# Block numbers read four at a time ahead of use, and the first layer's bf16 one-hots made by ScalarE in groups

## The chip, the cores and the metric

The kernel runs on one core of one Trainium2 chip. The metric is the device time of one execution in microseconds (us); lower is better. Engines are named as the profile names them: PE is TensorE (PEld its weight loads), DVE is VectorE, ACT is ScalarE, POOL is GpSimd, SP is SyncE.

## The reference, cut to what matters

A graph of 3,125 nodes with 128 features and 53,125 edges, sorted by destination, goes through four graph blocks one after the other. Block 1 has three attention layers, block 2 has two, and both compute per edge

```python
h = (x @ W).reshape(N, H, C)
e = leaky_relu(al_s[src] + al_d[dst], 0.2)
ex = exp(e - segment_max(e, dst)[dst])
alpha = ex / (segment_sum(ex, dst)[dst] + 1e-16)
out = segment_sum(alpha[:, :, None] * h[src], dst) + b
```

with H heads of C columns: 4 x 64, 4 x 64 and 1 x 128 in block 1, 4 x 32 twice in block 2. Block 3 is an attention over edges whose messages also hold the edge features (a gelu of a sum, a softmax over each destination, a sum by destination). Block 4 sums messages by destination without a softmax. So there are seven passes over all edges.

## The kernel before, in words

**Tiles and blocks.** A setup part sorts the edges by destination block (25 blocks of 128 nodes) into 440 tiles of 128 edges, so that all edges of a tile go to one block. `blk` holds, on one partition of SBUF, the block number of each tile; an instruction that reads or writes the block's columns needs that number in a register of its engine.

**The seven passes.** Each goes over the same 440 tiles in 24 chunks: one of 8 tiles, 21 of 20, one of 8 and one of 4 (`SIZES`). Inside a chunk the work goes in groups q of four tiles; a chunk of 20 has five, q = 0 to 4. Five passes are `gat_edges`, called here layer 1 to layer 5 (tables `l0a`, `l0b`, `l0c`, `l1a`, `l1b`); then come `edge_attention` and `edge_sums`.

**Layer pass, by engine.** Every engine has an instruction list of its own, written in a fixed order; semaphores tie them.

- POOL issues one indirect DMA per tile (L837), which gathers 128 source rows into a ring of three chunks. From the fourth chunk on it waits until the tiles three chunks back have been summed.
- ACT makes the float one-hots O of each group that assign a tile's edges to the 128 nodes of its block: Abs of (iota minus local destination) per tile (L1031), then one Relu of 1 minus that for the group (L1035). It also moves small results from PSUM to SBUF (`keep_dst_terms` L1042, `keep_src_terms` L1050, `put` L1057 and L1058) and computes the exps (L740, L744).
- DVE weighs the gathered rows group by group (`weigh`, L891), adds each tile's sum from PSUM into the accumulator column block (`add`, L902), and runs the softmax of the next chunk between the groups: `scan_steps` at q = 0, `carry_steps` at q = 1, `shift_steps` (L724 to L733) at q = 3.
- PE does the segment sum of each tile (`segment_sum`, L994), and the small products: `row_ends`, `carries`, `weights` (L751), `rescale_factor` (L761 to L763), `dst_terms` (L970, the destination's attention terms of the chunk two ahead, chosen by block number), and at the start of a chunk `logits` (L983, L984) of the next one. `logits` of chunk c + 1 waits for the gathers of chunk c + 1, and stands in PE's list ahead of the segment sums of chunk c.

**Structure built in layer 1** (`build=True`). For the chunk two ahead layer 1 also makes bf16 one-hots Ob (`onehots`, L852, on DVE), has PE transpose them (`structure`, L949) and ACT store them (`store_odt`, L1068) as ODT; SP writes them to memory, and the later passes read them back. `onehots`, `structure` and `store_odt` stand together at q = 3. Behind the transposes PE forms the lines of local destinations (L954 to L957, after DVE's copy `ld4`, L856), from which DVE builds the masks of that chunk (`masks`, L863 to L884) at q = 4. Ob and its PSUM tile have two buffers each.

**Registers.** `block_values(eng, t0, n)` reads n block numbers from `blk` into registers of an engine, at most ten in one instruction (L644). DVE calls it at the start of every chunk for the whole chunk, in all seven passes. PE calls it inside `dst_terms` in the layers, and at the start of a chunk, for the chunk two ahead, in `edge_attention`. `share(c, q, n)` spreads the groups of chunk c over the n groups of the current one.

**Edge attention.** DVE adds the gathered rows to the edge rows at the start of a chunk (`row_sums`, L1146, for the chunk two ahead), makes the weighted one-hots (L1174), adds (L1186) and forms dot products (`dots`, L1157) of the chunk two ahead against PE's query-key products (`query_keys`, L1224). ACT does the gelus.

Of the kernel before, what the change touches and what calls it, by code (L numbers as in the profile page):

```python
# [9 lines left out]
ALU = mybir.AluOpType  # L10
# [60 lines left out]
def gnn(nc, T, out):  # L71
# [4 lines left out]
    with ctx:  # L76
# [699 lines left out]
        def gat_edges(table, C, Hn, own, build):  # L776
# [21 lines left out]

            def meta_here(eng, c):
                eng.wait_ge(meta_in[c % 4], 16 * (c // 4 + 1))  # L800
# [4 lines left out]
            with nc.Block() as block:  # L805
# [36 lines left out]
                def _(v):  # L842
                    def onehots(c):

                        meta_here(v, c)
                        for q in range(SIZES[c] // 4):
                            gq = T0[c] // 4 + q
                            if gq >= 2:
                                v.wait_ge(ot_done.h, ot_done.at(gq - 2))
                            for i in range(4):  # L850
                                t = T0[c] + 4 * q + i
                                ins = v.tensor_scalar(Ob[gq % 2][:, i, :], iota_b[:, :], e_ld[:, t:t + 1], None, ALU.is_equal)  # L852
                            ins.then_inc(ob_done.h, 1)
# [52 lines left out]
                    if build:  # L906
# [5 lines left out]
                        onehots(0)  # L912
                        masks(0)
                    for c in range(-1, NCH):
                        n = SIZES[c] // 4 if c >= 0 else 1
                        nxt, ahead = c + 1 < NCH, build and c + 2 < NCH
                        blocks = block_values(v, T0[c], SIZES[c]) if c >= 0 else []
                        for q in range(n):
                            if c >= 0:
                                if q == 0:  # L920
                                    weigh(c, 0)
                                    sm.rescale(v, c, blocks[0], C)
                                if q + 1 < n:
                                    weigh(c, q + 1)
                                for i in range(4):
                                    add(T0[c] + 4 * q + i, blocks[4 * q + i])
# [4 lines left out]
                            if ahead and q == at_group(0.6, n):  # L931
                                onehots(c + 2)
# [6 lines left out]
                def _(pe):  # L939
                    def structure(c):  # L940

                        K, R, t0 = SIZES[c], 4 * SIZES[c], T0[c]
                        for q in range(K // 4):
                            gq = t0 // 4 + q
# [5 lines left out]
                            ins.then_inc(ot_done.h, 1)  # L950
                        pe.wait_ge(ld_done.h, ld_done.at(c))
# [8 lines left out]
                    def dst_terms(c):  # L960

                        blocks = block_values(pe, T0[c], SIZES[c])
# [33 lines left out]

                    if build:
                        structure(0)
                    dst_terms(0)
                    for c in range(-1, NCH):  # L1000
# [4 lines left out]
                        for q in range(n):  # L1005
                            if c >= 0:
                                for i in range(4):
                                    segment_sum(c, 4 * q + i)
                            if nxt and q == at_group(0.2, n):
# [3 lines left out]
                            if build and ahead and q == at_group(0.6, n):  # L1013
                                structure(c + 2)
# [7 lines left out]
                def _(a):  # L1022
# [37 lines left out]
                    def store_odt(c):  # L1060

                        for q in range(SIZES[c] // 4):
# [8 lines left out]
                    if build:  # L1071
                        store_odt(0)
                    keep_dst_terms(0)
                    onehot_group(0)
                    for c in range(-1, NCH):
# [4 lines left out]
                        for q in range(n):  # L1080
# [4 lines left out]
                            if build and ahead and q == at_group(0.6, n):  # L1085
                                store_odt(c + 2)
# [7 lines left out]
        def edge_attention(table):  # L1094
# [20 lines left out]
            with nc.Block() as block:  # L1115
# [21 lines left out]
                def _(v):  # L1137
# [49 lines left out]

                    for c in range(-2, NCH):
                        n = SIZES[c] // 4 if c >= 0 else 1
                        nxt, ahead = 0 <= c + 1 < NCH, c + 2 < NCH  # L1190
                        blocks = block_values(v, T0[c], SIZES[c]) if c >= 0 else []
# [3 lines left out]
                        for q in range(n):  # L1195
                            if c >= 0:
                                if q == 0:
                                    weighted_onehots(c, 0)
                                    sm.rescale(v, c, blocks[0], D)
                                if q + 1 < n:  # L1200
                                    weighted_onehots(c, q + 1)
                                for i in range(4):
# [472 lines left out]
```

## Time and profile before

| what | value |
|---|---|
| median of three runs | 6050.89 us (6048.63 to 6054.69) |
| profiled execution, its own time | 6049.0 us |
| its span, first to last instruction | 6047.2 us |
| PE, DVE, ACT, POOL busy, share of the span | 58%, 58%, 28%, 59% |
| mean granted TensorE clock | 0.638 of full |

The shares are means over passes that have different limits, so the profile is read pass by pass. Times inside rows count from the first instruction. A timeline row gives the start, the length, the engine, the line, the tiles, how many instructions were merged, and in brackets how long the engine had been idle just before and which work ended that idle time; "issue" there means that nothing the profile shows was waited for. Rows of register loads are marked with a q behind the engine's name and are not counted as busy.

### The profile page before, as it was taken

How to read it: one execution, taken by the hardware profiler on the slowest of the kernel's cores; microseconds unless marked ns; L12 is line 12 of the kernel's file. 1: busy time of each engine (PE TensorE's matmuls, PEld its weight loads, DVE VectorE, ACT ScalarE, POOL GpSimd, SP SyncE). 2: the span in 40 equal slices, each digit the busy share in tenths (PEclk: the TensorE clock that was granted, in tenths of full speed). 3: DMA queues.
4: the chain of work that ended last, by engine and by line, in shares of the span. 5: the costliest groups of instructions: out<-in, count | busy, mean ns of one | idle time of the engine just before them, and what ended most of it. 6: DMA issues, size and time to landing. Idle time of an engine off the chain costs nothing. (4 is left out here: it accounts for less than half of the span.)

```text
span 6047.2 us, 76036 instructions
## 1 busy us (share of the span) xinstructions
PE 3524.0 (58%) x19314; PEld 2831.5 (47%) x19314; DVE 3482.8 (58%) x11578; ACT 1674.6 (28%) x4443; POOL 3557.3 (59%) x3547
## 2 busy tenths in 40 slices
PE   5887267777447775366635666466634655534443
PEld 5877245555335453355524555355533544523333
DVE  8666467777746667355554545344464777753334
ACT  1222134343223333244423444244421222210000
POOL 0777475555267773477717775577704766307773
PEclk9877666666667776566555655555555566655555
DMA  5333243333044441222222222222212333201112
GB/s 220 114 106 105 69 121 96 97 89 82 7 125 123 121 115 24 68 78 76 75 35 75 79 79 49 73 78 78 72 21 91 114 111 113 60 19 53 53 53 39
DMA packets 297189, 492.35 MB, mean 81 GB/s; under 512 B 117381, under 2 KB 202706, under 8 KB 291523
## 3 DMA queue, kind: packets, MB, share of 16 engines
q0 software_dynamic: 125952, 291.63, 19.0%
q1 hardware_dynamic: 170819, 195.85, 10.0%
q8 instruction: 176, 2.88, 0.2%
q14 instruction: 242, 1.98, 0.1%
HBM read 398.47 MB, written 88.83 MB: 81 GB/s over the span
## 5 line engine op out<-in xcount | busy, mean ns | idle before, releaser
L994 PE MATMUL bank<-ring,O 128*128 128x264 f32 (+2 forms) x4400 | 1379.1, 473 | 449.7 <-DVE acc L902 413.0
L994 PEld LDWEIGHTS bank<-ring,O 128*128 128x128 f32 x4400 | 1009.1, 287 | 735.8 <-DVE acc L902 546.6
L902 DVE TENSOR_TENSOR acc<-acc,bank 128x264 f32 (+2 forms) x2200 | 758.5, 345 | 985.5 <-PE bank L994 781.5
L891 DVE TENSOR_TENSOR ring<-ring 128x512 f32<-128x512 f32 (+1 forms) x550 | 491.1, 893 | 354.3 <-issue 340.9
L1031 ACT ACTIVATE Otmp<-iota_f,meta 128x128 bf16<-128x128 f32 x2200 | 694.6, 386 | 0.0
L837 POOL DMA_INDIRECT ring<-table_l0a,meta x440 | 457.1, 1039 | 369.2 <-PE bank L994 183.7
L1132 POOL DMA_INDIRECT ring<-table_l,meta x440 | 422.9, 961 | 412.6 <-POOLq L1357 194.6
L1305 POOL DMA_INDIRECT ring<-table_l,meta x440 | 416.1, 946 | 321.5 <-ACTq L1298 187.7
L837 POOL DMA_INDIRECT ring<-table_l0b,meta x440 | 464.7, 1056 | 236.1 <-issue 120.6
L837 POOL DMA_INDIRECT ring<-table_l1a,meta x440 | 440.1, 1000 | 256.4 <-issue 123.1
L837 POOL DMA_INDIRECT ring<-table_l1b,meta x440 | 442.2, 1005 | 223.1 <-issue 124.3
L259 POOL DMA_INDIRECT sorted_edges<-rec,dest x416 | 405.8, 975 | 260.4 <-DVE dest L334 134.0
L837 POOL DMA_INDIRECT ring<-table_l0c,meta x440 | 427.2, 971 | 194.5 <-issue 124.0
L970 PE MATMUL bank<-Vp,ODT 128*128 x2200 | 287.8, 188 | 310.1 <-issue 226.9
L1342 PE MATMUL bank<-ring,O 128*128 128x128 f32 x880 | 243.4, 446 | 330.3 <-DMA ring<-table_l,meta 306.6
L1035 ACT ACTIVATE O<-Otmp,ones 128x512 f32<-128x512 bf16 x550 | 396.7, 721 | 70.7 <-PE bank L994 53.5
L970 PEld LDWEIGHTS bank<-Vp,ODT 128*128 128x128 bf16 x2200 | 226.2, 104 | 371.7 <-issue 322.1
L1342 PEld LDWEIGHTS bank<-ring,O 128*128 128x128 f32 x880 | 200.5, 300 | 373.1 <-DMA ring<-table_l,meta 313.5
L1242 PE MATMUL bank<-ring,O 128*128 128x129 f32 x880 | 234.4, 421 | 240.8 <-DVE O L1174 156.9
L983 PE MATMUL bank<-ident,adE 128*80 128x128 f32 (+3 forms) x720 | 179.3, 421 | 320.4 <-ACT asE L1050 309.8
L719 ACT ACTIVATE cdT<-bank 80x2 f32<-80x2 f32 (+3 forms) x144 | 23.8, 165 | 1185.1 <-PE bank L712 1185.1
L560 ACT ACTIVATE ring<-bank 128x128 f32<-128x128 f32 (+1 forms) x275 | 81.3, 298 | 881.6 <-PE bank L541 881.2
(294 smaller groups left out, 6831.3 us busy)
## 6 DMA issues: line engine op xcount, KB each, us to landing
ODT<-dst_onehots SPq DMA_DIRECT2D x105, 640.0 KB, 4.0
sorted_edges<-padt SPq DMA_DIRECT2D x20, 1452.0 KB, 30.3
ring<-sorted_edges SPq DMA_DIRECT2D x21, 1320.0 KB, 5.9
evr<-in_edge_attr SPq DMA_DIRECT2D x51, 512.0 KB
ring<-table_l,meta POOLq DMA_INDIRECT x880
dst_onehots<-ODT SPq DMA_DIRECT2D x21, 640.0 KB, 3.7
ring<-table_l0a,meta POOLq DMA_INDIRECT x440
ring<-table_l0b,meta POOLq DMA_INDIRECT x440
```

The costliest lines, as they stand in the source:

```text
L259: g.indirect_dma_start(out=rec_d[:, :], out_offset=bass.IndirectOffsetOnAxis(ap=dest[:, c:c + 1], axis=0), in_=rec[k % 3][:, i, :], in_off ...
L837: g.indirect_dma_start(out=ring[:, slot(c, i), 0:RW], out_offset=None, in_=table, in_offset=bass.IndirectOffsetOnAxis(ap=meta[:, T0[c] + i ...
L891: v.tensor_tensor(x[:, :, :, 0:C], x[:, :, :, 0:C], x[:, :, :, C:W1].to_broadcast([P, 4, Hn, C]), ALU.mult).then_inc(hx_done.h, 1)
L902: v.tensor_tensor(a, a, psS[t % 3][:, 0:WS], ALU.add).then_inc(ac_done.h, 1)
L970: ins = pe.matmul(psA[c % 2][:, i * NP:(i + 1) * NP], ODT[c % 2][:, i, :], Vp[:, ds(blocks[i], 1), 0:NP].rearrange("p a q -> p (a q)"), st ...
L994: pe.matmul(psS[t % 3][:, 0:WS], O[gq % 3][:, i % 4, :], ring[:, slot(c, i), 0:WS], start=True, stop=True).then_inc(sg_done.h, 1)
L1031: ins = a.activation(tmp[:, i, :], iota_f[:, :], ACT.Abs, scale=-1.0, bias=e_ld[:, t + i:t + i + 1])
L1035: a.activation(O[gq % 3][:, :, :], tmp[:, :, :], ACT.Relu, scale=-1.0, bias=ones[:, 0:1]).then_inc(o_done.h, 1)
L1132: g.indirect_dma_start(out=G2[:, gslot(c, i), :], out_offset=None, in_=table, in_offset=bass.IndirectOffsetOnAxis(ap=meta[:, T0[c] + i, 0: ...
L1242: pe.matmul(psS[t % 3][:, 0:D + 1], O[t // 4 % 3][:, i % 4, :], R2[:, slot(c, i), 0:D + 1], start=True, stop=True).then_inc(sg_done.h, 1)
L1305: g.indirect_dma_start(out=ring[:, slot(c, i), 0:D], out_offset=None, in_=table, in_offset=bass.IndirectOffsetOnAxis(ap=meta[:, T0[c] + i, ...
L1342: pe.matmul(psS[t % 3][:, 0:D], O[t // 4 % 3][:, i % 4, :], ring[:, slot(c, i), 0:D], start=True, stop=True).then_inc(sg_done.h, 1)
```

## The change

It has two parts, made together.

**Block numbers.** A small class keeps the loaded registers by group; `fetch` reads four, `take` hands them out.

```diff
+        class BlockValues:
+            def __init__(self, eng):
+                self.eng, self.kept = eng, {}
+            def fetch(self, gq):
+                if gq < NT // 4:
+                    self.kept[gq] = block_values(self.eng, 4 * gq, 4)
+            def take(self, gq):
+                return self.kept.pop(gq)
...
-                        blocks = block_values(v, T0[c], SIZES[c]) if c >= 0 else []
                         for q in range(n):
                             if c >= 0:
+                                blocks = values.take(T0[c] // 4 + q)
                                 if q == 0:
                                     weigh(c, 0)
                                     sm.rescale(v, c, blocks[0], C)
                                 if q + 1 < n:
                                     weigh(c, q + 1)
+                                values.fetch(T0[c] // 4 + q + 1)
                                 for i in range(4):
-                                    add(T0[c] + 4 * q + i, blocks[4 * q + i])
+                                    add(T0[c] + 4 * q + i, blocks[i])
```

DVE does this in all seven passes (in edge attention behind `weighted_onehots` of the next group, in the edge sums behind its one-hots). On PE the layers fetch the group for the chunk two ahead behind the segment sums of each group, and `dst_terms` takes them all:

```diff
                                 for i in range(4):
                                     segment_sum(c, 4 * q + i)
+                            if ahead:
+                                for x in share(c + 2, q, n):
+                                    values.fetch(T0[c + 2] // 4 + x)
```

In edge attention PE fetches the next group at the head of each `query_keys`, ahead of its twelve matmuls.

**One-hots of layer 1.** DVE keeps only the copy `ld4`, now at the last group; ACT makes Ob, one group ahead of its own store, and the groups are spread over the chunk:

```diff
-                            if ahead and q == at_group(0.6, n):
-                                onehots(c + 2)
+                            if ahead and q == n - 1:
+                                ld_copy(c + 2)
...
-                            if build and ahead and q == at_group(0.6, n):
-                                structure(c + 2)
+                            if build and ahead:
+                                transposes(c + 2, share(c + 2, q, n))
+                            if build and ahead and q == n - 1:
+                                lines(c + 2)
                             if nxt and q == at_group(0.8, n):
                                 sm.weights(pe, c + 1)
                                 sm.rescale_factor(pe, c + 1)
...
+                    def build_odt(c, groups):
+                        for q in groups:
+                            if q == 0:
+                                meta_here(a, c)
+                                bf16_onehots(T0[c] // 4)
+                            if q + 1 < SIZES[c] // 4:
+                                bf16_onehots(T0[c] // 4 + q + 1)
+                            store_odt(c, q)
+                    def bf16_onehots(gq):
+                        if gq >= 2:
+                            a.wait_ge(ot_done.h, ot_done.at(gq - 2))
+                        for i in range(4):
+                            t = 4 * gq + i
+                            ins = a.activation(Ob[gq % 2][:, i, :], iota_f[:, :], ACT.Abs, scale=-1.0, bias=e_ld[:, t:t + 1])
+                        alink(a, ins)
+                        a.activation(Ob[gq % 2][:, :, :], Ob[gq % 2][:, :, :], ACT.Relu, scale=-1.0, bias=ones[:, 0:1]).then_inc(ob_done.h, 1)
```

In PE's list at q = 4 the order is then: segment sums, transposes, `lines`, `weights`, `rescale_factor`, `dst_terms`. In DVE's list at q = 4: adds, `ld_copy`, `masks`. In ACT's list `build_odt` stands behind the float one-hots of the next group (and at q = 2 behind `keep_carries`) and ahead of the exps and of `put`.

## Rows read from the trace of the kernel before

**Rows 1.** Page, costliest groups: count, busy us, mean ns, idle before, releasers.

```profile
L891 DVE TENSOR_TENSOR ring<-ring 128x512 f32<-128x512 f32 (+1 forms) x550 | 491.1, 893 | 354.3 <-issue 340.9
L837 POOL DMA_INDIRECT ring<-table_l0a,meta x440 | 457.1, 1039 | 369.2 <-PE bank L994 183.7 <-issue 117.9 <-DMA meta<-sorted_edges 67.6
L837 POOL DMA_INDIRECT ring<-table_l0b,meta x440 | 464.7, 1056 | 236.1 <-issue 120.6 <-POOLq L1364 76.5 <-PE bank L994 39.0
L837 POOL DMA_INDIRECT ring<-table_l0c,meta x440 | 427.2, 971 | 194.5 <-issue 124.0 <-POOLq L1364 60.7 <-PE bank L994 9.8
```

**Rows 2.** Gathers of layer 3: duration ns min, median, max; first and last start.

```profile
L837 POOL DMA_INDIRECT ring<-table_l0c,meta x440: 940/944/1710, 2479.0 to 3039.0; - x147
```

**Rows 3.** Rescale L774, once a chunk: layers 1, 2 and edge attention, chunks 1 on.

```profile
L774 DVE TENSOR_TENSOR acc<-acc,bank x21: 417/419/421, 815.3 to 1529.4; 128x260 f32 x21
...
L774 DVE TENSOR_TENSOR acc<-acc,bank x21: 418/420/422, 1752.3 to 2335.3; 128x260 f32 x21
...
L774 DVE TENSOR_TENSOR acc<-acc,bank x22: 276/278/286, 4690.3 to 5310.1; 128x129 f32 x22
```

**Rows 4.** Register loads on DVE: four numbers alone, then the two loads of twenty.

```profile
L644 DVEq TENSOR_LOAD <-blk x1: 346/346/346, 1570.0 to 1570.0; - x1
...
L644 DVEq TENSOR_LOAD <-blk x2: 1068/1685/2302, 1135.0 to 1136.1; - x2
```

**Rows 5.** Timeline of one chunk of layer 1, rows of PE and DVE.

```profile
1103.60 6.06 PE L994 MATMUL bank<-ring,O 128*128 128x264 f32 x14 [1.40 <-issue]
...
1122.49 3.80 DVE L852 TENSOR_SCALAR Ob<-iota_b,meta 128x128 bf16<-128x128 bf16 x20
...
1123.28 1.26 PE L949 MATMUL bank<-identb,Ob 128*128 128x128 bf16 x8 [1.40 <-DVE Ob L852]
...
1126.03 0.30 DVE L856 COPY ld<-meta 128x80 f32<-128x80 f32 x1
...
1127.16 0.25 PE L957 MATMUL bank<-meta,ident 128*1 128x21 f32 x2
...
1130.30 0.23 PE L751 MATMUL bank<-ident,pT 80*128 80x80 f32 x1
...
1131.00 0.36 PE L763 MATMUL bank<-fac,oh 1*128 1x8 f32 x2
1131.24 0.28 DVE L863 COPY neT<-bank 80x128 f32<-80x128 f32 x1
...
1133.81 2.60 PE L970 MATMUL bank<-Vp,ODT 128*128 x20 [2.44 <-issue]
...
1134.67 0.23 DVE L884 TENSOR_TENSOR GB<-cmF,sgr 1x76 bf16<-1x76 f32 x1
...
1138.48 1.23 DVE L891 TENSOR_TENSOR ring<-ring 128x1024 f32<-128x1024 f32 x1 [3.58 <-issue]
1138.48 0.64 PE L984 MATMUL bank<-ident,asE 128*80 128x128 f32 x2
...
1139.81 5.04 PE L994 MATMUL bank<-ring,O 128*128 128x264 f32 x14 [0.69 <-issue]
```

**Rows 6.** ACT's timeline in the same chunk: one-hots of one group, one store.

```profile
1118.17 1.28 ACT L1031 ACTIVATE Otmp<-iota_f,meta 128x128 bf16<-128x128 f32 x4
1119.48 0.72 ACT L1035 ACTIVATE O<-Otmp,ones 128x512 f32<-128x512 bf16 x1
...
1126.99 0.60 ACT L1068 ACTIVATE ODT<-bank 128x512 bf16<-128x512 bf16 x1 [0.38 <-PE bank L949]
```

**Rows 7.** Timeline of layer 2, end of one chunk.

```profile
2014.26 2.66 PE L970 MATMUL bank<-Vp,ODT 128*128 x20 [2.62 <-issue]
...
2014.95 1.22 DVE L891 TENSOR_TENSOR ring<-ring 128x1024 f32<-128x1024 f32 x1 [3.05 <-issue]
```

**Rows 8.** Timeline of layer 3, start of one chunk.

```profile
2925.28 0.24 ACT L1050 ACTIVATE asE<-ring 128x20 f32<-128x20 f32 x1 [3.99 <-DMA ring<-table_l0c,meta]
```

**Rows 9.** Timeline of edge attention, start of one chunk.

```profile
4900.28 0.69 DVE L1146 TENSOR_TENSOR ring<-ring 128x512 f32<-128x512 f32 x1 [3.29 <-issue]
...
4904.56 2.18 PE L1242 MATMUL bank<-ring,O 128*128 128x129 f32 x8 [7.14 <-DVE O L1174]
```

More of the change, by code:

```diff
@@ L797, in gat_edges, with share @@
             last_group = lambda c: T0[c + 1] // 4 - 1
+            def share(c, q, n):
+                m = SIZES[c] // 4
+                return range(q * m // n, (q + 1) * m // n)
             def meta_here(eng, c):
@@ L842, in _, with ld_copy @@
                 def _(v):
-                    def onehots(c):
+                    def ld_copy(c):
                         meta_here(v, c)
[L846 to L853, printed above, removed]
                         if c:
@@ L911, in _ @@
                         link(v, v.memset(bw[:, :], 0.0))
-                        onehots(0)
+                        ld_copy(0)
                         masks(0)
+                    values = BlockValues(v)
+                    values.fetch(0)
                     for c in range(-1, NCH):
@@ L939, in _, with transposes @@
                 def _(pe):
[L940 to L944, printed above, removed]
+                    def transposes(c, groups):
+                        for q in groups:
+                            gq = T0[c] // 4 + q
                             pe.wait_ge(ob_done.h, ob_done.at(gq))
@@ L960, in dst_terms @@
                     def dst_terms(c):
-                        blocks = block_values(pe, T0[c], SIZES[c])
+                        blocks = [b for q in range(SIZES[c] // 4) for b in values.take(T0[c] // 4 + q)]
                         if build:
@@ L995, in segment_sum @@
                                   start=True, stop=True).then_inc(sg_done.h, 1)
+                    values = BlockValues(pe)
+                    for q in range(SIZES[0] // 4):
+                        values.fetch(q)
                     if build:
-                        structure(0)
+                        transposes(0, range(SIZES[0] // 4))
+                        lines(0)
                     dst_terms(0)
@@ L1071, in _ @@
                     if build:
-                        store_odt(0)
+                        build_odt(0, range(SIZES[0] // 4))
                     keep_dst_terms(0)
@@ L1084, in _ @@
                                 sm.keep_carries(a, c + 1)
-                            if build and ahead and q == at_group(0.6, n):
-                                store_odt(c + 2)
+                            if build and ahead:
+                                build_odt(c + 2, share(c + 2, q, n))
                             if nxt and q == at_group(0.6, n):
@@ L1196, in _ @@
                             if c >= 0:
+                                blocks = values.take(T0[c] // 4 + q)
                                 if q == 0:
@@ L1201, in _ @@
                                     weighted_onehots(c, q + 1)
+                                values.fetch(T0[c] // 4 + q + 1)
                                 for i in range(4):
-                                    add(T0[c] + 4 * q + i, blocks[4 * q + i])
+                                    add(T0[c] + 4 * q + i, blocks[i])
                             if nxt and q == at_group(0.0, n):
@@ L1217, in _, with query_keys @@
                 def _(pe):
-                    def query_keys(c, q, blocks):
+                    def query_keys(c, q):
+                        blocks = values.take(T0[c] // 4 + q)
+                        values.fetch(T0[c] // 4 + q + 1)
                         for i in range(4):
@@ L1317, in onehots @@
                         ins.then_inc(o_done.h, 1)
+                    values = BlockValues(v)
+                    values.fetch(0)
                     onehots(0)
                     for c in range(NCH):
-                        blocks = block_values(v, T0[c], SIZES[c])
                         for i in range(SIZES[c]):
                             t = T0[c] + i
-                            if t % 4 == 0 and t // 4 + 1 < NT // 4:
-                                onehots(t // 4 + 1)
+                            if t % 4 == 0:
+                                blocks = values.take(t // 4)
+                                if t // 4 + 1 < NT // 4:
+                                    onehots(t // 4 + 1)
+                                values.fetch(t // 4 + 1)
                             v.wait_ge(sg_done.h, sg_done.at(t))
```

18 lines of the change are left out of this document (11 added, 7 removed).

## The prediction

> **What bounds the kernel now.** I went from the page's costliest groups to the pace of each pass, then to timelines of one chunk. The first thing to see is who paces a pass. In layer 3 POOL waits for PE for only 9.8 us in all [rows 1], and its gathers go out evenly, 560 us for 439 steps [rows 2]: 1.276 us a tile, 25.5 us for a chunk of 20. That is 0.971 us of work and about 0.30 us of gap each (the 124.0 us of "issue" over 440). At a chunk's start ACT waits for the gathers to land [rows 8], and behind ACT stand the logits and all segment sums. Layer 3 is paced by POOL. Layers 4 and 5 and the edge sums show the same picture, so four of the seven passes have this limit.
>
> Layer 1 is not: POOL stands waiting for PE's sums for 183.7 us [rows 1]. Its chunks come every (1529.4 - 815.3) / 20 = 35.7 us [rows 3]. Layer 2 lies between: a chunk takes (2335.3 - 1752.3) / 20 = 29.15 us [rows 3], while POOL by itself would need 464.7 us of work and 440 gaps of 0.30 us, 597 us or 27.1 us a chunk [rows 1]. Edge attention takes (5310.1 - 4690.3) / 21 = 29.5 us [rows 3] against POOL's 25.5.
>
> The second thing is a hole at every chunk's start. `weigh` has 340.9 us of idle time put down to "issue" [rows 1]. In layer 1 it is 3.58 us between the end of the masks and the first `weigh` [rows 5], and the two register loads of ten fill it, 1.07 and 2.30 us [rows 4]. Layer 2 has 3.05 us there [rows 7], edge attention 3.29 us ahead of the row sums [rows 9]. PE has a hole of its own in front of `dst_terms`: 2.44 us in layer 1 [rows 5], 2.62 in layer 2 [rows 7].
>
> **Part 1, the loads.** A load of four alone takes 0.346 us [rows 4]; five make 1.7 us a chunk instead of 3.4. More important is the place. On DVE the fetch stands behind a `weigh` of 1.2 us that is still executing, so it costs nothing; at q = 4 there is no such `weigh`, and it shows up to 0.35 us ahead of the adds; I take 0.25. On PE it stands behind queued matmuls and ahead of a wait for DVE; I take nothing in the layers. If a load follows others too soon, it may cost what the second load of ten shows, 2.30 / 10 = 0.23 us a number, 0.92 for four; that is the upper bound, nothing the lower. I take 0.35, since groups are 4 to 6 us apart and the nearer row is the lone load.
>
> The Trainium skill ("Runtime: NRT & Kernel Launch", section "Instruction fetch mechanics") puts a register load at about 200 ns a register even in bulk. By it a load of four would be an estimated 0.8 us and twenty numbers 4.0 us either way, so that only hiding would gain; the lone load's row speaks against it, the second load's row for it.
>
> *Layer 2.* PE's chain decides the next chunk: `dst_terms`, ACT's copy, logits, segment sums. Without its hole it ends 2.5 us sooner, less the 0.25 at q = 4: 2.25 us a chunk, to 26.9. POOL's own 27.1 is now as long. The pace allows 2.0 us a chunk at most; two limits so near each other seldom both keep their mean, so I take 1.7 x 20 = 34 us (bounds 20 and 42).
>
> *Edge attention.* DVE is the late engine: at the chunk's start PE waits 7.14 us for its one-hots [rows 9]. The 3.29 us fall away whole. Against it: PE's fetch now stands ahead of each `query_keys`, where DVE waits for the products in some groups; bounded by nothing and by 5 x 0.35, I take 0.4, and 0.25 at q = 4 on DVE. Net 2.65 us on 21 chunks, 56 us (bounds 45 and 66). The pace, 26.9, stays above POOL's 25.5.
>
> *The four passes paced by POOL.* The hole lies inside a wait for the gathers [rows 8]. Only behind the last gather, some two chunks, can it count: about 1 us each, 4 us (0 to 6).
>
> **Part 2, layer 1.** Taken from DVE: 20 one-hots, 3.80 us at q = 3 [rows 5]. `shift_steps` and the adds of q = 4 come that much sooner. Given to ACT: per group four Abs and a Relu, 1118.17 to 1120.20, 2.0 us [rows 6], 110 times, 220 us. ACT's round per group is then 2.0 + 2.0 + 0.60 for the store [rows 6], 4.6 us against about 6.4 of the new pace; it makes Ob one group ahead of the transposes, and O two ahead of the sums, so I cost it at nothing. If that cover fails, see rival D. PE's four transposes, 0.63 us [rows 5], are spread; where PE waits for DVE at a group's start they are hidden, where PE leads (q = 3) they delay it; I take 0.7 us a chunk.
>
> Moved, and against the gain: `ld_copy` now stands behind the adds of q = 4, and `lines` behind it on PE, so DVE waits out a round trip before the masks. From the copy's start to the end of the lines it took 1126.03 to 1127.41, 1.4 us [rows 5]. Behind `lines` on PE are queued `weights`, `rescale_factor`, `dst_terms` and the logits; all now wait for the last add, where they used to start two adds earlier.
>
> The sum for the chunk shown, with the first segment sum at 0 and the next at 36.2 (1103.60, 1139.81). Adds of q = 4 ended at 27.6, just as the masks started (1131.24); they end at 27.6 - 3.8 = 23.8, with the 0.7 lost to transposes won back because those adds no longer queue behind `structure`. Lines are ready at 25.3. *DVE:* masks took 1131.24 to 1134.90, 3.7 us, so the first `weigh` starts at 29.0 where it started at 34.9; its end is at 30.2. *PE:* `weights` to the end of `rescale_factor` 1130.30 to 1131.36, 1.1 us; `dst_terms` without the hole and everything up to the end of the logits 1133.81 to 1139.12, 5.3 us. That is 25.3 + 6.4 = 31.7, with 0.4 for the weight loads and waits between them 32.1. PE's chain decides: 4.1 us sooner. Less 0.3 for the fetch at q = 4 and the shorter chunks of the pair, 3.8 us on 20 chunks: 76 us (bounds 60 and 92). POOL's layer 1 work, 457.1 + 132 over 22 chunks [rows 1], 26.8 us, stays below 32.
>
> The Trainium skill ("ScalarE: Activation LUTs", section "Rules for kernel authors") advises VectorE, not ScalarE, for cheap elementwise work. The rows agree on the price, 0.19 us a tile on DVE and 0.50 on ACT; by the rule the time would come out longer only if ACT's list were the late one, which is rival D.
>
> **Sum.** 76 + 34 + 56 + 4 = 170 us. The profiled execution took 6049.0 us (span 6047.2), 1.9 below the median of the runs: 5879, say 5880 us, 2.8% less.
>
> **Rivals.**
>
> A. *Layer 1's gain is eaten by order.* Copy, lines and masks in a row, and ACT's stores that wait for PE's transposes, could take back two thirds; for it speaks that PE's whole tail now hangs on DVE's last add. Layer 1 gives 25: 6049 - 119 = 5930.
>
> B. *Small loads are not small.* 0.92 us each, as in the second load of ten. Hidden on DVE but for q = 4 (0.65 more in each of 62 chunks), and ahead of `query_keys` on PE some 2 us a chunk. 63 + 24 + 10 + 4 = 101: 5948. The lone load speaks against it.
>
> C. *More than the sum.* DVE's chain in layer 1 would allow 5.9 us a chunk; if PE's tail is shorter than I built it, 4.8 x 20 = 96, with the upper bounds of the others 42 + 66 + 6: 5839.
>
> D. *ACT becomes the bound of layer 1, slower.* ACT's list is in order: a store waits for PE's transposes, which stand behind the segment sums. If the float one-hots run late by one group, each group costs ACT's 4.6 us, PE's four sums of 0.88 us (6.06 / 14 x 2 [rows 5]) and 0.63 of transposes in a row, 8.7 us or 43.6 a chunk: 7.9 x 21 = 166 us lost, against 94 won elsewhere: 6121. It decides from about 40.2 us a chunk. Against it: O has three buffers and is made ahead.
>
> E. *No change*: the hole is only filled by another wait in every pass; 6049. Against it: PE, too, waits for DVE there.
>
> **How the numbers follow.** The sum 0.55, A 0.17, B 0.08, C 0.13, D 0.05, E 0.02. A measurement of this kernel tells some 0.2%, 12 us, from no change. Faster 0.93, same 0.02, slower 0.05. The terms' bounds give 5843 to 5924; the range takes in most of A, B and C: 5838 to 5945.
>
> **What would show it.** Register loads four at a time at 0.35 us; no hole ahead of `weigh`, `dst_terms` or the row sums; rescales every 32 us in layer 1, 27.4 in layer 2, 26.9 in edge attention and unchanged in layers 3 to 5; in layer 1 a DVE wait of about 1.1 us ahead of the masks. Wrong would be: ACT late with O (PE waiting for L1035), loads of 0.8 us and more, or PE waiting for Ob.

## The result, and the profile after

The changed kernel takes 5816.53 us, the median of four runs (5810.84 to 5818.97); the kernel before, run beside it, takes 6051.77 us (6048.63 to 6054.69). The ratio is 0.961 with a 95% interval of 0.9593 to 0.9627: 235 us less, where 170 were forecast, and below the low end of the range, 5838. A second measurement, beside later experiments, gave 5822.9 us and 0.9621 (0.9608 to 0.9634). The profiled run took 5810.84 us, its span 5809.1 us.

First the page's costliest groups of the changed kernel, for the lines of [rows 1] (`weigh` is L899 now, the gathers L854),

```profile
L854 POOL DMA_INDIRECT ring<-table_l0a,meta x440 | 469.4, 1067 | 222.0 <-issue 123.9
...
L854 POOL DMA_INDIRECT ring<-table_l0b,meta x440 | 463.7, 1054 | 209.8 <-issue 120.0
...
L854 POOL DMA_INDIRECT ring<-table_l0c,meta x440 | 429.3, 976 | 195.4 <-issue 119.8
L899 DVE TENSOR_TENSOR ring<-ring 128x512 f32<-128x512 f32 (+1 forms) x550 | 490.9, 893 | 49.6 <-ACT ring L1079 43.6
```

and from the waits of 850 to 1400 us, in layer 1 (total, times, longest):

```profile
POOL ring L854 <- PE bank L1006: 28.9, 29, 19.7
```

The 340.9 us of "issue" ahead of `weigh` are gone but for 0.5, and of POOL's 183.7 us of waiting for PE in layer 1 there are 30.1 left in all. The rescales, once a chunk, give the pace of three passes, over the same chunks as [rows 3]:

```profile
L787 DVE TENSOR_TENSOR acc<-acc,bank x21: 415/417/419, 820.2 to 1394.9; 128x260 f32 x21
...
L787 DVE TENSOR_TENSOR acc<-acc,bank x21: 415/417/419, 1617.4 to 2168.7; 128x260 f32 x21
...
L787 DVE TENSOR_TENSOR acc<-acc,bank x22: 273/276/284, 4511.5 to 5074.0; 128x129 f32 x22
```

Layer 1 comes every 28.7 us (forecast 32), layer 2 every 27.6 (27.4), edge attention every 26.8 (26.9). From the first gather's start to the last add's end, against the kernel before, layer 1 lost 134.9 us (forecast 76), layer 2 33.3 (34), edge attention 60.1 (56), the other four passes 11.2 together (4). One term is wrong: layer 1.

The register loads of 550 us of layer 1, on DVE and on PE, for [rows 4]:

```profile
L644 DVEq TENSOR_LOAD <-blk x95: 339/343/351, 853.8 to 1394.2; - x95
L644 PEldq TENSOR_LOAD <-blk x92: 328/332/336, 850.1 to 1387.6; - x92
```

Four numbers cost 0.34 us, as taken. Next the timeline of the changed kernel at the border of two chunks of layer 1, for [rows 5]. The chunk's first segment sum began at 1078.74, so 1101.82 is its offset 23.1.

```profile
1100.44 0.43 DVE L910 TENSOR_TENSOR acc<-acc,bank 128x264 f32 x1 [0.21 <-DVE acc L910]
...
1100.78 0.39 DVE L864 COPY ld<-meta 128x80 f32<-128x80 f32 x1
...
1101.23 0.31 PE L966 MATMUL bank<-ident,ld 128*80 128x128 f32 x1 [1.30 <-DVE ld L864]
...
1101.52 0.58 ACT L1105 ACTIVATE ODT<-bank 128x512 bf16<-128x512 bf16 x1
...
1101.54 0.25 PE L969 MATMUL bank<-meta,ident 128*1 128x21 f32 x2
...
1101.82 0.29 DVE L871 COPY neT<-bank 80x128 f32<-80x128 f32 x1 [0.65 <-PE bank L969]
...
1102.96 0.57 PE L776 MATMUL bank<-fac,oh 1*128 1x8 f32 x2
...
1103.46 1.43 PE L982 MATMUL bank<-Vp,ODT 128*128 x20
...
1104.92 0.37 ACT L1063 ACTIVATE adE<-bank 128x240 f32<-128x240 f32 x1 [2.28 <-PE bank L982]
...
1105.77 1.22 DVE L899 TENSOR_TENSOR ring<-ring 128x1024 f32<-128x1024 f32 x1
...
1105.83 1.54 PE L995 MATMUL bank<-ident,adE 128*80 128x128 f32 x6 [0.95 <-DVEq L894]
...
1107.59 1.09 PE L1006 MATMUL bank<-ring,O 128*128 128x264 f32 x2
```

The forecast order is there: last add, copy, lines on PE, masks. But the lines are out at 23.1 where 25.3 was forecast, `dst_terms` take 1.43 us where 2.60 were kept, `weigh` starts on the heels of the masks at 27.0 (29.0 forecast), and the logits wait 0.95 us for the masks' last instruction (L894). PE's chain, which was to decide, waits for DVE's; so it does in 12 of the 14 chunks 4 to 17.

To compare kernels (the experiments below explain their names), the mean layer 1 chunk (chunks 4 to 17 of each trace, by the ends of the adds) is cut into four stretches: "border", from a chunk's last add to the next one's first; "q=0 to 3", on to add 15; "step", on to add 16, where the one-hots stood; "q=4", the last three. The last columns are the passes' times against the kernel before, in us, from one profiled execution each.

```
kernel               border q=0-3  step   q=4   chunk | layer 1  layer 2  edge att.
before               10.40  16.59  6.43  2.43  35.85 |
changed               8.22  16.24  2.20  2.02  28.68 | -134.9   -33.3   -60.1
loads only            7.26  16.33  6.41  2.44  32.44 |  -65.2   -32.0   -60.9
one-hots only        12.53  16.30  1.83  1.97  32.63 |  -47.3    +2.4    +5.0
DVE's loads only      9.21  16.36  6.34  2.20  34.11 |  -33.5   +10.4   -61.0
PE's loads only      10.42  16.50  6.46  2.44  35.82 |   -0.9   -31.5    +8.3
spare products       10.48  16.29  6.42  2.47  35.66 |   -2.1    +3.8    -2.8
single loads          8.20  16.90  3.18  1.97  30.25 |  -98.4   -14.8   +10.0
DVE spread            8.58  17.51  2.74  1.92  30.75 |  -98.2   -32.8   -60.9
late terms            8.31  16.60  2.20  1.98  29.09 | -125.9   -33.4   -60.4
terms repeated        8.35  16.29  2.20  1.98  28.82 | -131.1   -29.4   -61.8
changed, again        8.21  16.47  2.21  1.98  28.87 | -129.5   -32.8   -61.6
store first           8.19  16.49  2.22  1.98  28.88 | -132.2   -29.7   -61.7
lines at q=2          7.24  17.19  2.20  1.95  28.58 | -141.4   -32.9   -62.6
copy at q=2           7.89  16.61  2.20  1.95  28.65 | -135.7   -33.4   -62.1
no last fetch         8.24  16.51  1.83  2.00  28.58 | -135.3   -30.4   -63.3
both                  7.78  16.57  1.82  1.94  28.11 | -149.9   -33.3   -62.9
```

### The profile page after: what moved, and what is told of

Read it like the earlier page. It is cut to its first block and busy times, and to the rows that moved or that the text cites. A ratio compares the mean times of both kernels' runs of the same rounds, so it can differ in the third digit from the quotient of the medians.

```text
span 5809.1 us, 77012 instructions
## 1 busy us (share of the span) xinstructions
PE 3364.0 (58%) x19314; PEld 2715.4 (47%) x19314; DVE 3420.7 (59%) x11138; ACT 1873.5 (32%) x4993; POOL 3558.5 (61%) x3547
## 5 line engine op out<-in xcount | busy, mean ns | idle before, releaser
L1006 PE MATMUL bank<-ring,O 128*128 128x264 f32 (+2 forms) x4400 | 1346.0, 463 | 468.2 <-DVE acc L910 444.2
L1006 PEld LDWEIGHTS bank<-ring,O 128*128 128x128 f32 x4400 | 985.4, 282 | 740.4 <-DVE acc L910 585.6
L854 POOL DMA_INDIRECT ring<-table_l0a,meta x440 | 469.4, 1067 | 222.0 <-issue 123.9
L854 POOL DMA_INDIRECT ring<-table_l1a,meta x440 | 435.9, 991 | 255.7 <-POOLq L1411 121.9
L854 POOL DMA_INDIRECT ring<-table_l0b,meta x440 | 463.7, 1054 | 209.8 <-issue 120.0
L854 POOL DMA_INDIRECT ring<-table_l1b,meta x440 | 434.0, 986 | 224.0 <-issue 120.7
L854 POOL DMA_INDIRECT ring<-table_l0c,meta x440 | 429.3, 976 | 195.4 <-issue 119.8
L899 DVE TENSOR_TENSOR ring<-ring 128x512 f32<-128x512 f32 (+1 forms) x550 | 490.9, 893 | 49.6 <-ACT ring L1079 43.6
L995 PEld LDWEIGHTS bank<-ident,adE 128*80 128x80 f32 (+3 forms) x720 | 127.6, 215 | 534.9 <-issue 496.9
L1389 PEld LDWEIGHTS bank<-ring,O 128*128 128x128 f32 x880 | 193.9, 290 | 379.1 <-DMA ring<-table_l,meta 312.8
L1377 DVE TENSOR_TENSOR acc<-acc,bank 128x128 f32 x440 | 125.3, 285 | 351.1 <-PE bank L1389 292.1
```

The lines of the kernel that those rows point to most:

```text
L854: g.indirect_dma_start(out=ring[:, slot(c, i), 0:RW], out_offset=None, in_=table, in_offset=bass.IndirectOffsetOnAxis(ap=meta[:, T0[c] + i ...
L899: v.tensor_tensor(x[:, :, :, 0:C], x[:, :, :, 0:C], x[:, :, :, C:W1].to_broadcast([P, 4, Hn, C]), ALU.mult).then_inc(hx_done.h, 1)
L995: pe.matmul(psZ[0:R, 0:P], adE[c % 2][:, q, 0:R], ident[:, :], start=(q == 0), stop=False)
L1006: pe.matmul(psS[t % 3][:, 0:WS], O[gq % 3][:, i % 4, :], ring[:, slot(c, i), 0:WS], start=True, stop=True).then_inc(sg_done.h, 1)
L1389: pe.matmul(psS[t % 3][:, 0:D], O[t // 4 % 3][:, i % 4, :], ring[:, slot(c, i), 0:D], start=True, stop=True).then_inc(sg_done.h, 1)
```

## The experiments

Two theories for layer 1's extra gain, and a rival: **T1**, the spread transposes raise PE's granted clock (0.67 before, 0.80 after in the same 550 us), and PE paces the adds; **T2**, `dst_terms` no longer wait for their block numbers one by one; **R**, neither: the sum misjudged what order and holes cost.

### The two parts apart

The edits are shown shortened. *Loads only* is the changed kernel with this taken back:

```diff
-def bf16_onehots(gq): ...   (ACT, a group at a time)
+def onehots(c): ...         (DVE, behind the adds of q=3, as before)
-transposes(c + 2, share(c + 2, q, n)); if q == n - 1: lines(c + 2)
+if q == at_group(0.6, n): structure(c + 2)
```

> The changed kernel with the one-hots' part undone: block numbers are read four at a time, DVE makes the bf16 one-hots bunched behind the adds of q=3 as in the kernel before. By the prediction's terms: layer 2, edge attention and the POOL-paced passes gain all their 94 us, layer 1 only the load hole of weigh (PE's chain decides there): 45 us, 2.2 us a chunk. Together about 5910 us (5903 to 5918), layer 1's period 33.5 us or more. By the theory that dst_terms falls from 2.60 to about 1.4 us as soon as PE's block numbers lie in registers (T2), layer 1 gains another 1.1 us a chunk, some 23 us: about 5888 us, period 32.5 us. By the theory that only the spread transposes raise PE's granted clock in layer 1 (T1), the clock there stays at 0.67 and the time goes with T2 or without.

Measured 5879.75 us, 0.9714 (0.9698 to 0.9731): beyond the prediction's terms, near T2. The chunk's gain of 3.4 us lies almost all at the border, 3.14. The granted clock in layer 1 is 0.70. DVE's chain decides here already: in every chunk the logits wait 1.6 to 2.6 us for the masks.

*One-hots only* is the kernel before with the second part alone (ACT's one-hots, spread transposes, `ld_copy` and `lines` at the end of q=4); the block numbers are read at a chunk's start as before.

> The kernel before with only the one-hots' part: ACT makes them in groups of four, transposes spread over the groups, block numbers read at the start of a chunk as before. By the prediction's terms layer 1 gains 3.8 us a chunk of DVE's one-hots less 1.4 us that the holes of the loads give back, 45 to 50 us: about 6003 us, all other passes within 4 us. By T1 (the spread transposes raise PE's granted clock in layer 1 from 0.67 to 0.75 or more, and the adds that PE paces come closer together) another 20 to 40 us: 5965 to 5985 us. If the clock in layer 1 stays below 0.70 here, T1 falls.

Measured 6004.21 us, 0.9921 (0.9904 to 0.9938): the number that the prediction's terms gave, though the clock rose to 0.75. T1's extra 20 to 40 us did not come. The step to q=4 fell by 4.6 us, but the border grew by 2.13. That is near the 2.1 us that the prediction's sum leaves for the new order, but by luck, since another wait made it: PE's second load of ten, ahead of `dst_terms`, took 3.9 us, against 2.4 in the kernel before. The loads of one chunk, first before, then here:

```profile
L644 PEldq TENSOR_LOAD <-blk x2: 1513/1961/2409, 1129.6 to 1131.1; - x2
...
L644 PEldq TENSOR_LOAD <-blk x2: 1072/2508/3943, 1112.6 to 1113.7; - x2
```

Why it took longer was not looked for. In this run PE's chain holds the border (the logits wait for ACT's copy behind `dst_terms` in every chunk). In the kernel before DVE's load held it: there the logits end 1.0 us, in the mean, before the first segment sum, which waits for `weigh`. The two parts alone give 65.2 and 47.3 us in layer 1; together 134.9, 22 more than their sum.

### The loads by engine

*DVE's loads only* and *PE's loads only* put `BlockValues` on one engine of the kernel before:

```diff
 # DVE's loads only
-blocks = block_values(v, T0[c], SIZES[c])
+blocks = values.take(gq); ...; values.fetch(gq + 1)     (DVE; PE's as before)
```

> The kernel before with DVE's block numbers alone read four at a time ahead of use (PE's as before). By the prediction's steps edge attention gains nearly all its 56 us (DVE's hole before the weighted one-hots decides there), layer 2 almost nothing (0 to 5 us: PE's load in front of dst_terms decides), layer 1 10 to 15 us: about 5980 us. Were PE's load hidden anyway, layer 2 would gain 30 us here already: 5950 us.

> The kernel before with PE's block numbers alone read four at a time ahead of use (DVE's as before). By the prediction's steps layer 2 gains 28 to 34 us, edge attention 0 to 10 us, layer 1 nothing as long as dst_terms keeps 2.60 us and weigh's load on DVE decides: about 6015 us. By T2 dst_terms falls to 1.4 to 1.6 us in both layers, and layer 1 gains up to 1 us a chunk: 5995 to 6000 us.

Measured 5947.01 us, 0.9829 (0.9813 to 0.9845), and 6028.54 us, 0.9961 (0.9947 to 0.9975). The split is the predicted one: edge attention's 61 us are DVE's alone, layer 2's 31.5 PE's alone. Both totals miss their forecasts, by 33 us less and 13 us more. With DVE's loads the POOL-paced passes gain 23 us and layer 1 some 20 more than expected, while layer 2 loses 10; with PE's loads edge attention loses 8 where 0 to 10 were to be won, and the POOL-paced passes another 7. These losses have no explanation here. In layer 1 DVE's loads give 33.5, PE's nothing, and both 65.2: whichever load is left holds the border (with DVE's changed the logits wait for ACT's copy behind `dst_terms` in every chunk, with PE's DVE still stands idle for 3.6 us ahead of the first `weigh`). That is why a part's worth can't be added up from runs of one part.

T2's mechanism shows in the instructions of `dst_terms` in one chunk: first the kernel before, whose register operations (one of 46 ns ahead of each product) and products run in step over 2.4 us,

```profile
L970 PEldq FUSED_REGOPS  x20: 46/46/46, 1133.7 to 1136.1; - x20
...
L970 PE MATMUL bank<-Vp,ODT x20: 188/189/192, 1133.8 to 1136.2; 128*128 x20
```

then PE's loads only, where the sequencer began them 2.2 us ahead of the first product, while PE was still at earlier work, and the products start within 0.6 us:

```profile
L987 PEldq FUSED_REGOPS  x20: 46/46/46, 1131.0 to 1133.7; - x20
...
L987 PE MATMUL bank<-Vp,ODT x20: 172/173/191, 1133.2 to 1133.8; 128*128 x20
```

From first start to last end the twenty take 2.6 us in layer 1 before, 1.4 with PE's loads only, 1.4 with loads only, 1.9 in the changed kernel (means).

### The clock

*Spare products* adds work to the kernel before, and moves PE's register load behind the waits and products ahead of `dst_terms`:

```diff
+for _ in range(3): pe.matmul(psA[c % 2][:, 0:240], ident, brow[:, 0, 0:240])   # ahead of dst_terms' load
+# and one behind the adds of q=0 and q=1
```

> The kernel before with spare f32 products of 240 columns on PE in layer 1: three in front of dst_terms, where PE stands idle while its sequencer loads the block numbers, and one each behind the groups q=0 and q=1; their result is overwritten, the output is the same. It is to raise PE's granted clock there (0.67) without any other part of the change. If the higher clock is what gave layer 1 more than forecast, the adds that PE paces (q=0 and q=3, 0.78 to 0.90 us apart) come closer to 0.66 and a chunk is 1 us or more shorter: about 6027 us. If order and holes gave it, the chunk stays within 0.5 us: 6044 to 6060 us.

Measured 6048.13 us, 0.9996 (0.9986 to 1.0005). The windows of layer 1 of this kernel, with the granted clock third from the right,

```profile
850.00:1400.00 550.00, 414.39 (x1855) 293.95 (x1854) 394.23 (x1195) 216.51 (x569) 330.00 (x315) 0.74 0.36 96
```

show 0.74 against 0.67, and the chunk is 0.19 us shorter. The run alone could hide a gain, since the products and the moved load may cost time of their own. But one-hots only, without them, raised the clock to 0.75, and there too q=0 to 3 fell by only 0.3 us. T1 falls as the cause; the clock is worth some tenths of a microsecond a chunk. The changed kernel's own row, for comparison:

```profile
850.00:1400.00 550.00, 403.67 (x2096) 293.91 (x2095) 425.83 (x1107) 430.79 (x1166) 393.80 (x365) 0.80 0.44 112
```

### What hides a load, and who makes the one-hots

*Single loads* changes one line of the changed kernel, DVE's fetch:

```diff
-self.kept[gq] = block_values(self.eng, 4 * gq, 4)
+self.kept[gq] = [b for t in range(4) for b in block_values(self.eng, 4 * gq + t, 1)]   # on DVE
```

> The changed kernel with each group's four block numbers read on DVE by four loads of one number each (PE as changed). If the place of the loads is what counts, behind a weigh that is still executing, they stay hidden but for the last group of a chunk: 0 to 0.4 us a chunk, 5817 to 5840 us. If what counts is that a load of four is short, four loads (up to 1.4 us in a row) show in every group where DVE is late: 1 us in each of some 300 groups and more, 60 to 120 us: 5880 to 5940 us.

Measured 5955.62 us, 0.9842 (0.9826 to 0.9859): 139 us worse than the changed kernel, more than either theory. One number costs nearly what four cost:

```profile
L644 DVEq TENSOR_LOAD <-blk x364: 298/308/326, 850.5 to 1397.3; - x182
```

so a group's four take 1.23 us, 0.89 more than one load of four. At q=4, with no cover, the step pays it in full (2.20 to 3.18). At q=1 to 3 a `weigh` of 1.2 us hides most of it; edge attention, whose cover is 1.1 us of weighted one-hots, pays 70 us, 3.3 a chunk. Place and length count together: a load is hidden as far as the instructions it stands behind still run.

*DVE spread* keeps the changed order, but DVE makes each group's bf16 one-hots ahead of its adds:

```diff
-bf16_onehots(gq)              # ACT
+v.tensor_scalar(Ob[gq % 2][:, i, :], iota_b, e_ld[:, t:t + 1], None, ALU.is_equal)   # DVE, 4 a group
```

> The changed kernel with the bf16 one-hots made by DVE again, but a group of four at a time ahead of the adds of each group; transposes, stores and lines stay where the change has them. If layer 1's gain from this part is DVE's 3.8 us a chunk that went to ACT, it is lost: 70 to 78 us, about 5890 us. If it is the spreading (PE's transposes out of q=3, adds of q=4 no longer behind them), much of it stays: DVE waits for POOL or PE in some groups and hides a part of 0.76 us a group: 5830 to 5860 us.

Measured 5855.53 us, 0.9675 (0.9659 to 0.9691), within the range forecast for the spreading. Against loads only, the spreading, with the new order of copy and lines that goes with it, gives 24 us, and ACT's taking over 39 more.

### Which chain decides in the changed kernel

*Late terms* adds two products of 240 columns ahead of `dst_terms`, *terms repeated* issues ten of them again:

```diff
+for _ in range(2): pe.matmul(psA[c % 2][:, 0:240], ident, brow[:, 0, 0:240])   # late terms
-for i in range(SIZES[c]):
+for i in [*range(SIZES[c]), *range(10)]:                                        # terms repeated, layer 1
```

> The changed kernel with two f32 products of 240 columns on PE in front of dst_terms in layer 1, about 1 us more in PE's chain each chunk (their result is overwritten). If PE's chain decides the chunk, as the prediction had it, 20 chunks pay all of it: 18 to 24 us, about 5838 us. If the masks on DVE decide and logits wait 0.95 us for them, nearly all of it is hidden: 0 to 5 us, 5815 to 5822 us.

> The changed kernel with the first ten of each chunk's twenty dst_terms in layer 1 issued once more behind the twenty (the same values into the same places): some 1.2 us more in PE's chain at 0.125 us each, which is about what dst_terms lost against the prediction's 2.60 us. If the shorter dst_terms is why PE's chain no longer decides, logits come later than the end of the masks and a chunk pays 1.2 us less the spare 0.5 to 0.95: 6 to 15 us, 5822 to 5832 us. If PE's chain decides in full, 20 chunks pay 1.2: about 5841 us. If it has spare time in plenty, nothing: 5815 to 5819 us.

Measured 5824.88 us, 0.9627 (0.9611 to 0.9643), and 5818.14 us, 0.9623 (0.9607 to 0.9639); the border grew by 0.1 us in both. The first lies a little above the range for no effect (5815 to 5822), but only 2 us above the changed kernel's second measurement. Neither lengthened PE's chain as meant: under the spare products the sequencer ran ahead and `dst_terms` fell to 0.89 us, and thirty took 2.2 us against 1.9 for twenty. They speak against PE's chain, weakly. The next run takes time out of it instead. *Store first* turns ACT's order in a chunk's last group:

```diff
+if q == n - 1: build_odt(c + 2, share(c + 2, q, n))
 onehot_group(T0[c] // 4 + q + 1)
-build_odt(c + 2, share(c + 2, q, n))
```

> The changed kernel with only ACT's order in the last group turned (store before the next float one-hots). In the changed kernel PE reaches dst_terms after rescale_factor, 1.4 us behind that store, since the lines wait for DVE's copy. If DVE's copy, lines and masks in a row decide the chunk there, nothing moves: 5810 to 5819 us. If PE's tail decides it, as the prediction had it, dst_terms start sooner: 10 to 20 us less, 5797 to 5806 us.

> The changed kernel once more, beside the two that follow: 5811 to 5819 us.

Measured 5822.38 us, 0.9616 (0.9603 to 0.9629), beside 5822.9 us for the changed kernel again. `dst_terms` now take 1.5 us, and the border is the same to 0.02 us. PE's chain has room in the changed kernel; DVE's copy, lines and masks decide.

Three runs shorten DVE's chain. *Lines at q=2* moves `ld_copy` and `lines` to q=2 and ACT's next bf16 one-hots ahead of `keep_carries`; *copy at q=2* moves `ld_copy` alone; *no last fetch* also reads DVE's numbers two groups ahead, so that q=4 has no load:

```diff
-if ahead and q == n - 1: ld_copy(c + 2)
+if ahead and q == at_group(0.4, n): ld_copy(c + 2)       # ahead of the adds
-values.fetch(gq + 1)
+for x in (q=0: gq+1, gq+2; q=1 to 3: gq+2; q=4: none): values.fetch(x)   # no last fetch
```

> The changed kernel with ld_copy and PE's lines moved from the end of q=4 to q=2, ld_copy ahead of the adds, and ACT's next bf16 one-hots ahead of keep_carries. If DVE's chain (lines, masks, first weigh) decides layer 1's chunks, the round trip to PE, 0.7 us of wait and the copy, falls out of it: 0.5 to 1.3 us a chunk, 10 to 26 us: about 5795 us, layer 1's period 27.4 to 28.2 us (POOL's own floor there is about 27). If PE's chain decided, as the prediction had it, the lines ahead of it come sooner too, but dst_terms, copy and logits stay: the masks wait vanishes and the period falls by no more than 0.3 us: 5810 to 5817 us.

> The changed kernel with ld_copy alone moved from behind the adds of q=4 to ahead of the adds of q=2; PE's lines stay at the end of q=4. PE no longer waits 1.3 to 1.5 us for the copy in front of the lines, so the masks start about 1 us sooner, and dst_terms still stand behind rescale_factor, where the sequencer can run ahead. If order costs 1 us a chunk, 12 to 20 us are won: about 5800 us. If PE's pace at q=3 and 4 takes it back, as in the run with the lines at q=2, nothing: 5812 to 5818 us.

> As the run before, and DVE's fetch goes two groups ahead, so that q=0 has two loads (behind a weigh and the rescale) and the last group of a chunk, which has no weigh or weighted one-hots to hide a load, has none. The load shows there in full, 0.25 to 0.4 us a chunk in layer 1 and edge attention by the earlier runs: 10 to 16 us less than the run before, about 5788 us. If the load at the last group is hidden by something else already, the same as the run before.

Measured 5814.37 us, 0.9611 (0.9595 to 0.9627); 5812.86 us, 0.9611 (0.9595 to 0.9627); 5806.12 us, 0.9599 (0.9583 to 0.9615). All three miss what DVE's chain alone would have given (5795, 5800 and 5788), and none moves layer 1's chunk below 28.5 us: with the lines at q=2 the border falls by 1 us and q=0 to 3 takes it back (half of it at q=3, whose segment sums now stand behind the lines in PE's list); without the last fetch the step falls by 0.37 and the border takes it back. The last one's timeline shows why, on PE and ACT:

```profile
1100.17 0.72 ACT L1061 ACTIVATE O<-Otmp,ones 128x512 f32<-128x512 bf16 x1
...
1100.80 0.58 ACT L1110 ACTIVATE ODT<-bank 128x512 bf16<-128x512 bf16 x1
...
1101.52 2.64 PE L987 MATMUL bank<-Vp,ODT 128*128 x20 [1.32 <-ACT ODT L1110]
...
1103.65 1.22 DVE L902 TENSOR_TENSOR ring<-ring 128x1024 f32<-128x1024 f32 x1
...
1104.91 1.54 PE L1000 MATMUL bank<-ident,adE 128*80 128x128 f32 x6 [0.75 <-ACT asE L1076]
```

```profile
L987 PEldq FUSED_REGOPS  x20: 46/46/46, 1101.4 to 1103.9; - x20
```

PE now waits 1.32 us for ACT's last store, which stands behind the float one-hots; the register operations start only when it is over, at 1101.4, so `dst_terms` are back at 2.64 us, and the logits come 1.26 us behind the start of the first `weigh`, where the changed kernel's come 0.06 behind it. PE's chain decides here. *Both* therefore joins this kernel with the turned order of ACT:

> As the run with the early copy and no fetch at a chunk's last group, and in that group ACT stores the last transposed one-hots before it makes the next float one-hots (2.0 us), not behind them. In the run before PE waited 1.32 us there for ACT's store, and dst_terms, with the sequencer held by that wait, took 2.64 us. If PE's tail (store, dst_terms, copy, logits) sets the chunk once DVE's masks are early, dst_terms start 1 us sooner and run faster, and the masks decide again: 0.8 to 1.2 us a chunk, period 27.5 to 27.9 us, about 5787 us. If something else holds the chunk at 28.6 us (POOL, the adds), nothing: 5802 to 5809 us.

Measured 5798.24 us, 0.9579 (0.9566 to 0.9592), 24.7 us below the changed kernel in the same comparison. The logits wait for the masks again:

```profile
1097.47 2.09 PE L987 MATMUL bank<-Vp,ODT 128*128 x20
...
1101.14 1.54 PE L1000 MATMUL bank<-ident,adE 128*80 128x128 f32 x6 [1.59 <-DVEq L897]
```

The gain is half of what was expected (28.1 us a chunk, not 27.5 to 27.9). In four of the fourteen chunks ACT's copy of the source terms, ahead of the logits, now waits 1.4 to 2.6 us for gathers, and the first add comes 8.1 to 9.3 us behind the last one, where the other ten take 7.2 to 7.7:

```profile
930.60 0.35 ACT L1076 ACTIVATE asE<-ring 128x80 f32<-128x80 f32 x1 [2.29 <-DMA ring<-table_l0a,meta]
```

Without these waits the mean chunk would be 27.7 us (an estimate from the same trace), as expected; POOL begins to set the pace. This is the fastest version found.

## Why the prediction was wrong in size

**What bounds the kernel, and the holes**: right. The holes ahead of `weigh`, `dst_terms` and the row sums are gone; layer 2 and edge attention came out within 4 us of their terms, each from the engine named. The four POOL-paced passes gave 11.2 us instead of 4, 8.9 of them in layer 5. DVE's loads alone gave 12.1 there and PE's none, but what they shorten was not looked for.

**Part 1's price**: right. 0.34 us for four; rival B is out. Hidden on DVE but for q=4, where 0.25 was taken and 0.37 measured (2.20 against 1.83 without that fetch).

**Part 2, layer 1**: the failed step is the sum of the chunk, "PE's chain decides: 4.1 us sooner"; the term of 76 us measured 135. By stretches of the mean chunk, 7.2 us were gained where 3.8 were forecast:

- The adds, first to last, were to lose 3.8 less 0.3 for the fetch; they lost 25.45 - 20.46 = 5.0. The 0.7 charged for the spread transposes was never paid: the first adds of q=1, 2 and 3 follow the group before by 2.89, 3.30 and 1.61 us, before by 2.88, 3.30 and 1.64. So their removal from q=4 was a clean gain: 4.6 with the one-hots, as in one-hots only, less 0.37 for the fetch. The other 0.75 is closer adds within the groups, part of it the clock, 0.2 by the spare products; the rest was not taken apart, and 0.2 of it was missing when the changed kernel was profiled again.
- The border was to lose only 0.3. The prediction had PE's logits end 8.3 us behind the last add and DVE's first `weigh` start 5.2 behind it. DVE's chain came out as built: the mean start of `weigh` is 4.8, and DVE waits 0.65 ahead of the masks, where about 1.1 was named. PE's logits end at 6.9, although they wait for the masks: copy and lines take 0.9 us instead of 1.4, and `dst_terms` 1.9 instead of 2.6. So DVE's chain decides, and the border lost 2.2. (The hole of 2.44 us ahead of `dst_terms` in [rows 5] stands in every other chunk of the kernel before; in those between it is 0.7 to 1.2.)
- The parts agree: loads only lost 3.14 at the border, and the new order then gave back 0.96. The prediction kept 2.60 us for `dst_terms`, a duration that in [rows 5] was already set by the hole ahead of them; with the load gone the sequencer works out their addresses during `rescale_factor`. T2 is thus shown as a mechanism. As the cause of the extra gain it is not: copy at q=2, with 2.6 us for `dst_terms`, has the same chunk, and in loads only, where the logits wait for the masks anyway, 1.2 us more in `dst_terms` would just have fitted (an estimate from its trace). R comes nearest: the sum misjudged which chain holds the border, and what the one-hots cost where they stood.

**ACT**: not the bound, rival D is out; its store ahead of or behind the float one-hots changes nothing until DVE's chain is shorter. One sign of being wrong did show: PE waits for ACT's float one-hots in 16 places, 13.7 us in the 550. It costs nothing here, since with the lines at q=2 that wait is gone and the step is the same. **Rival A** is real but small: order costs 1 us a chunk here, not two thirds of the term. **Rival C** named the right mechanism, DVE's chain instead of PE's, and its 96 us for layer 1 was still too little, since it left the adds at the forecast's pace.

The Trainium skill ("Runtime: NRT & Kernel Launch", section "Instruction fetch mechanics") puts a register load at about 200 ns a register even in bulk. The traces, whose loads read `blk` in SBUF, differ: 308 ns for one, 342 for four; of the loads on DVE only the second load of ten, 230 ns a number, comes near it [rows 4].

## What to carry to other kernels

A duration in a profile belongs to the place it was measured in: twenty products behind a register load took 2.6 us because the sequencer worked in step with them, and under half of that once it could run ahead. When two chains stand level, removing a part from one shows little, so charge a chain's end only after both have been rebuilt, and expect the halves of a change to be worth less alone than together. Read registers in groups of four, behind an instruction longer than the load, and not at a point with nothing in flight.

## What the hardware showed that was not expected

A register load has a nearly fixed price up to four numbers (308 ns for one, 342 for four on DVE), while eight took 596 to 606 ns in the kernel before (843 once, in layer 1) and ten 1068 or 2302 [rows 4]. A load of ten that follows another on PE took 2.4 us in the kernel before and 3.9 in one-hots only, for a reason that no run here shows. In these traces a wait in PE's queue that is not yet met stops the address work of the products behind it: `dst_terms` took 0.89 us behind busy PE and 2.64 behind an unmet wait, with the same twenty products. PE's granted clock in layer 1 rose from 0.67 to 0.74 by spare products alone, and the pass took the same time within 2.1 us.
